# GraphSAGE layers of a four-network GNN: gamma, beta and the ReLU as one ScalarE activation instead of VectorE operations

## The diff under test

After the norm's multiply on VectorE, ScalarE computes relu(gamma * z + beta) in one activation. VectorE then only adds the residual; in layer 0 that sum takes the bias of the residual too. VectorE does the multiplies of both tiles of a round ahead of the two sums, where it finished one tile before the next. ScalarE's new operations stand behind both reciprocal square roots of the round.

```diff
-    sage = lambda i: norm(1 + i) + [f"scaled_norm{i}", f"added{i}"] + (["residual_mm", "relu"] if i == 0 else [])
+    sage = lambda i: norm(1 + i) + [f"relu{i}", f"added{i}"] + (["residual_mm"] if i == 0 else [])
@@ scalar
+            def sage_layer(ph, t, bs, i):
+                norm_of(ph, t, bs, 1 + i)
+                per_tile(ph, t, bs, f"relu{i}", [f"normed{1 + i}"],
+                         lambda b: fn(Z[b][:, :], Z[b][:, :], ACT.Relu, scale=bcol[f"g{i}"], bias=bcol[f"be{i}"]))
+
@@ scalar, chain and sage_phase
-                    norm_of(ph, t, bs, 1 + i)
+                    sage_layer(ph, t, bs, i)
@@ vector
             def sage_layer(ph, t, bs, i):
                 for b in bs:
                     norm_of(ph, t, [b], 1 + i, Z)
-                    wait(dve, ph, f"normed{1 + i}", t, b)
-                    v.tensor_scalar(Z[b][:, :], Z[b][:, :], bcol[f"g{i}"], bcol[f"be{i}"], ALU.mult, ALU.add)\
-                        .then_inc(sem_of(ph, "scaled_norm"), per(ph))
-
-                    wait(dve, ph, f"scaled_norm{i}", t, b)
+                for b in bs:
+                    wait(dve, ph, f"relu{i}", t, b)
                     if i == 0:
-                        v.tensor_scalar(Z[b][:, :], Z[b][:, :], 0.0, bcol["bres"], ALU.max, ALU.add)\
-                            .then_inc(sem_of(ph, "relu"), per(ph))
-                        wait(dve, ph, "relu", t, b)
                         wait(dve, ph, "residual_mm", t, b)
-                        op = v.tensor_tensor(Y[b][:, :], PB[b][:, :], Z[b][:, :], ALU.add)
+                        op = v.scalar_tensor_tensor(Y[b][:, :], PB[b][:, :], bcol["bres"], Z[b][:, :], ALU.add, ALU.add)
                     else:
-                        op = v.scalar_tensor_tensor(Y[b][:, :], Z[b][:, :], 0.0, Y[b][:, :], ALU.max, ALU.add)
+                        op = v.tensor_tensor(Y[b][:, :], Z[b][:, :], Y[b][:, :], ALU.add)
                     op.then_inc(sem_of(ph, "added"), per(ph))
```

## The computation

```python
def _layer_norm(h, g, b):
    mu = jnp.mean(h, axis=-1, keepdims=True)
    var = jnp.var(h, axis=-1, keepdims=True)
    return (h - mu) * jax.lax.rsqrt(var + EPS) * g + b
...
for i in range(3):
    residual = x @ w_res + b_res if i == 0 else x
    agg = segment_sum(x[edge_src], edge_dst) * inv_deg
    h = agg @ w_l[i] + b_l[i] + x @ w_r[i]
    h = jax.nn.relu(_layer_norm(h, gamma[i], beta[i]))
    x = h + residual
return x @ w_fc + b_fc
```

## Where the time went without the edit

| what | value |
|---|---|
| median of 3 runs | 5843.06 us (5840.74 to 5847.84) |
| the profiled execution's own time | 5845.62 us |
| its span | 5843.8 us |
| TensorE matmul (PE) busy | 4337.1 us, 74% |
| VectorE (DVE) busy | 3401.8 us, 58% |
| ScalarE (ACT) busy | 2803.6 us, 48% |
| GpSimd (POOL) busy | 2849.0 us, 49% |
| mean granted TensorE clock | 0.889 |
| chain that ended last, by engine | PE 50%, DVE 19%, issue 13%, POOL 10%, ACT 6% |

### Its profile

How to read it: one execution, slowest core, us unless ns; L and a number is a source line. 1 busy time by engine, 2 the same in 40 slices (tenths; PEclk the granted TensorE clock), 3 DMA queues, 4 the chain that set the end, 5 groups by cost and what they waited for, 6 DMA issues and landing times.

```text
span 5843.8 us, 55925 instructions
## 1 busy us (share of the span) xinstructions
PE 4337.1 (74%) x11377; PEld 1914.9 (33%) x11377; DVE 3401.8 (58%) x5155; ACT 2803.6 (48%) x4096; POOL 2849.0 (49%) x3238
## 2 busy tenths in 40 slices
PE   4898989887777776768788898777777878643442
PEld 2343334333323232323333343333333333221221
DVE  3665656566776767657687676565556565411110
ACT  2666666664555555545455555333444444421111
POOL 4777777755242432047464553333042221477776
PEclk9999999998888888889999999888889989876676
DMA  2111111112122121135354443232222221221111
GB/s 42 55 51 48 49 48 49 52 48 66 49 67 61 50 67 41 49 88 146 90 155 126 121 141 98 68 92 74 60 64 84 64 81 47 70 62 49 49 49 26
DMA packets 539036, 408.35 MB, mean 70 GB/s; under 512 B 362733, under 2 KB 365341, under 8 KB 538813
## 3 DMA queue, kind: packets, MB, share of 16 engines
q1 hardware_dynamic: 446788, 334.23, 18.6%
q0 software_dynamic: 89600, 71.67, 6.2%
q10 hardware_dynamic: 2444, 0.54, 0.0%
HBM read 236.48 MB, written 170.78 MB: 70 GB/s over the span
## 4 chain that ended last, share of the span: by engine, by line
PE 50%; DVE 19%; issue 13%; POOL 10%; ACT 6%; SPq 1%; DVEq 0%; DMA 0%; ACTq 0%; POOLq 0%
PE PA L434 22%; PE PB L425 14%; PE PB L434 7%; POOL rows L1449 6%; PE PA L458 3%; POOL out L1462 2%; DVE DN L949 2%; DVE AG L949 2%; PE PB L419 2%; DVE EF L949 2%; DVE R L888 2%; ACT R L652 1%; DVE Z L862 1%; DVE X L862 1%; DVE Z L869 1%
## 5 line engine op out<-in xcount | busy, mean ns | idle before, releaser
L1377 POOL DMA_INDIRECT rows<-table,gi x1000 | 976.9, 977 | 385.3 <-issue 283.5
L425 PE MATMUL PB<-R,mean_block 128*128 128x512 f32 x2022 | 1055.7, 637 | 145.8 <-ACT R L650 127.3
L650 ACT ACTIVATE R<-PA,bcent 128x512 f32<-128x512 f32 x1011 | 685.1, 687 | 930.2 <-PE PA L434 924.9
L652 ACT ACTIVATE R<-PB,eps 128x512 f32<-128x512 f32 x1011 | 694.6, 687 | 386.5 <-PE PB L425 386.5
L862 DVE SCALAR_TENSOR_TENSOR X<-PA,bcent,R 128x512 f32<-128x512 f32 x567 | 418.7, 749 | 774.2 <-ACT R L652 758.8
L1377 POOL DMA_INDIRECT rows<-in_x,gi x600 | 599.5, 999 | 216.0 <-issue 175.5
L434 PE MATMUL PA<-Y,wcentred 128*128 128x512 f32 x888 | 496.4, 660 | 217.0 <-DVE Y L880 187.1
L1324 POOL COPY gi<-src_slot 128x8 int32 (+1 forms) x125 | 30.4, 243 | 1203.1 <-PE PA L411 597.8
L425 PEld LDWEIGHTS PB<-R,mean_block 128*128 128x128 f32 x2022 | 337.4, 196 | 838.4 <-issue 610.8
L862 DVE SCALAR_TENSOR_TENSOR Z<-PA,bcent,R 128x512 f32<-128x512 f32 x444 | 331.2, 746 | 297.1 <-ACT R L652 295.5
L888 DVE SCALAR_TENSOR_TENSOR R<-PA,bias,R 128x512 f32<-128x512 f32 x296 | 218.2, 749 | 435.1 <-PE PA L458 302.2
(11 more groups left out here) (198 smaller groups left out, 7403.5 us busy)
## 6 DMA issues: line engine op xcount, KB each, us to landing
table<-rows_o SPq DMA_DIRECT2D x150, 256.0 KB
table<-rows_o SPq DMA_DIRECT2D x300, 128.0 KB
SAME<-same_d SPq DMA_DIRECT2D x150, 256.0 KB
X<-state SPq DMA_DIRECT2D x125, 256.0 KB
DEG<-inv_degree_d SPq DMA_DIRECT2D x100, 256.0 KB
rows<-in_x SPq DMA_DIRECT2D x98, 256.0 KB, 3.4
out<-rows_o SPq DMA_DIRECT2D x98, 256.0 KB, 2.4
rows<-table,gi POOLq DMA_INDIRECT x1400
```

The costliest lines, as they stand in the source:

```text
L425: mm(PB[b][:, :], mean_block[:, :], R[b][:, :], start=True, stop=True)\
L650: lambda b: fn(R[b][:, :], PA[b][:, :], ACT.Square, bias=bcent[:, c:c + 1]))
L652: lambda b: fn(R[b][:, :], PB[b][:, :], ACT.Abs_reciprocal_sqrt, bias=eps[:, :]))
L1377: g.indirect_dma_start(to[b][:, c * D:c * D + D], None, from_, column_of(gi[b], 8 * k + j))\
```

## A guess before measuring

The prediction took d0 to d5 as bound by latency, TensorE waiting for VectorE's sum, and src as nearly filled by TensorE. Minus 105 us and plus 55 us gave minus 50 us: 5793 us, range 5705 to 5875 us.

## Measured

Slower: a run takes 0.62% more time than it did.

The changed kernel takes 5881.33 us (median of four runs, 5880.84 to 5884.20) beside 5845.45 us for the kernel before on the same chip: ratio 1.0062, 95% interval 1.0044 to 1.0079. It is slower by about 36 us, where 50 us less was forecast.

A forecast was written before the change was run, and what follows sets the result against it.

The forecast's parts named there:

- Src is near TensorE's limit and loses about 55 us to ScalarE's activations: In src, where TensorE is busy 645 of 730 us, activations delay the next round's squares: plus 55 us.
- half of 1.38 us for each of 78 rounds: In src, 78 rounds take 1.38 us more of ScalarE each, 108 us; half was taken to show: plus 55 us.
- From d0 to d5 a round whose second sum is awaited gains 1.3 us, 105 us in all: From d0 to d5, some 70 waits gain 1.3 us each, 90 us, plus 15 us at VectorE's queue: minus 105 us.
- the 15 us that the prediction had put on VectorE's queue: From d0 to d5, some 15 us more are gained where VectorE's queue holds up its scans.
- ScalarE's price appears in src only: ScalarE's added work was charged in src alone, plus 55 us; the sum charged none from d0 to d5.
- The prediction's strongest way to the slower side: Activations wait for VectorE's multiplies, src shows all 108 us, d phases are delayed too: about 5890 us; slower had chance 0.26.
- the 108 us: In src, ScalarE's added work over 78 rounds at 1.38 us each, of which the forecast charged half.
- VectorE's relief is worth about 105 us: From d0 to d5, earlier second sums give 90 us and VectorE's queue ahead of its scans 15 us: minus 105 us.

## Looking back

### Why the prediction was wrong

The main cause of the slower kernel: the two activations hold ScalarE for 1.5 to 1.7 us of every GraphSAGE round, and outside src also while they wait for VectorE's multiply; ScalarE works in order between two of TensorE's products, so TensorE gets its operands later. Without the activations and their hand-over, and otherwise as changed, the kernel took 5738.83 us; with them 5881.33. This cost of 142.5 us is more than the 110 us by which VectorE's lighter rounds, without the activations, went below the kernel before. Put into the kernel before, with no wait and no reader, the same activations alone took src from 1323.9 to 1381.3 us, where the change took it to 1381.4.

Point by point:

- *Src is near TensorE's limit and loses about 55 us to ScalarE's activations.* This held: 57.5 us, nearly all of it in the 65 GraphSAGE rounds that follow another, which went from 4.95 to 5.82 us. The way to it was less exact, and the close number is in part luck: it took half of 1.38 us for each of 78 rounds, where the half was a guess, and an activation is 0.81 us, not 0.69 like the root. The operand that is new against the other activations is the scale, a column per partition, beside the bias: the tanh, which also reads SBUF and has the bias alone, takes 0.722 us, and this one 0.813; on half of the columns it takes 0.600. The Trainium skill, "ScalarE: Activation LUTs", What ACT_TABLE_LOAD costs, puts about 93 ns on each such pointer operand and 0.833 ns on each column. The rows here agree: 91 ns for the scale, and 0.83 ns a column between 256 and 512 columns.
- *From d0 to d5 a round whose second sum is awaited gains 1.3 us, 105 us in all.* This is the step that failed: it gave every wait of TensorE for the sum of layers 1 and 2 the price of a second tile's sum, read from one round of d3. These phases gained 21 us in the full change, and nothing (3755.6 beside 3752.2 us) when src kept the form of before. TensorE's wait for these sums fell only from 186.5 to 162.0 us. With each wait of before put to the sum that ended it, 39 of the 56 were for a round's first sum, 179.0 us in all, and 17 for the second, only 7.5 us in all. In the very round of d3 that the prediction used, root to root took 8.10 us before and 8.00 after. Its rows before, and then after:

```profile
3217.43 0.69 ACT L652 ACTIVATE R<-PB,eps 128x512 f32<-128x512 f32 x1 [1.02 <-PE PB L425]
...
3220.57 1.95 PE L434 MATMUL PA<-Y,wcentred 128*128 128x512 f32 x2 [2.36 <-DVE Y L880]
...
3222.89 1.69 PE L434 MATMUL PA<-Y,wcentred 128*128 128x512 f32 x2 [0.37 <-DVE Y L880]
...
3225.53 0.69 ACT L652 ACTIVATE R<-PB,eps 128x512 f32<-128x512 f32 x1 [0.17 <-PE PB L425]
```

```profile
3233.50 0.69 ACT L652 ACTIVATE R<-PB,eps 128x512 f32<-128x512 f32 x1 [0.48 <-PE PB L425]
...
3236.05 0.69 DVE L879 TENSOR_TENSOR Y<-Z,Y 128x512 f32<-128x512 f32 x1
...
3236.89 3.37 PE L434 MATMUL PA<-Y,wcentred 128*128 128x512 f32 x4 [2.62 <-DVE Y L879]
3236.92 0.69 DVE L879 TENSOR_TENSOR Y<-Z,Y 128x512 f32<-128x512 f32 x1 [0.17 <-ACT Z L657]
...
3241.50 0.69 ACT L652 ACTIVATE R<-PB,eps 128x512 f32<-128x512 f32 x1 [0.45 <-PE PB L425]
```

  The second sum ends at 3237.61, 4.11 us after the first root instead of 5.31, so 1.2 us sooner, much as forecast. But TensorE starts on the first tile's sum, and that comes 0.25 us later. After its idle time TensorE's four products ran at a granted clock of 0.56 on average, near the lower level of 1.2 GHz, and kept it busy for 3.4 to 3.5 us, before as after, so the second sum was needed only some 1.7 us after the first. Before, TensorE had waited 0.37 us for it, and that is all that an earlier second sum could win here. The row with these 0.37 us stood among those that the prediction rested on, and its idle time did not enter the sum. Busy time and clock (the column before the last two) over the four products, before and then after:

```profile
3220.50:3224.40 3.90, 3.46 (x4) 1.21 (x5) 2.02 (x3) 0.69 (x1) 2.83 (x3) 0.56 0.15 42
```

```profile
3236.90:3240.20 3.30, 3.30 (x5) 1.31 (x6) 0.69 (x1) 0.69 (x1) 2.55 (x3) 0.56 0.97 348
```

  In d0, where 163.0 of the 186.5 us lie, the round is another one. There the node tiles' multiplies stand behind the edge tiles' scans in VectorE's queue, and TensorE waits for the first sum (a round of d0, before):

```profile
1727.71 0.69 ACT L652 ACTIVATE R<-PB,eps 128x512 f32<-128x512 f32 x1 [0.48 <-PE PB L425]
...
1731.61 1.28 DVE L949 TENSOR_TENSOR_SCAN DEG<-SAME,carry,ones 64x512 f32<-64x512 f32 x1
1732.92 0.75 DVE L862 SCALAR_TENSOR_TENSOR Z<-PA,bcent,R 128x512 f32<-128x512 f32 x1
...
1735.27 2.04 PE L434 MATMUL PA<-Y,wcentred 128*128 128x512 f32 x2 [6.80 <-DVE Y L880]
```

  Here VectorE's relief did pay, by more than the 15 us that the prediction had put on VectorE's queue: the 26 GraphSAGE rounds of d0 that follow another went from 11.4 to 10.2 us, 31 us in all. Half of that was lost again in the 13 rounds right behind them, which went from 13.3 to 14.5 us (13.4 with the activations alone, which wait for nothing). There ScalarE stands in front of its activations until VectorE reaches the multiply, the edge tiles' exponentials stand behind them, and VectorE in turn waits for these; before, it did not. Both waits, in d0 after the change:

```profile
ACT Z L657 <- DVE Z L867: 72.8, 26, 4.5
...
DVE DC L1000 <- ACT DC L737: 28.3, 13, 2.2
```

- *ScalarE's price appears in src only.* This was the other half of the failure: the sum had no term for it in d0 to d5. TensorE's wait for squares grew from 96.1 to 161.2 us there too. With the activations alone it grew to 122.7, and these phases lost 20 us. The prediction's strongest way to the slower side, at 5890 us, had it, as "the d phases pay a like delay in the other stream's rounds". Its other part, that the activations wait for the multiplies in src and all of the 108 us shows there, did not come: in src ScalarE waited 2.5 us for them and the phase lost 57.5. So that its number is close is in part luck too.
- *VectorE's relief is worth about 105 us.* Without the activations the changed order and the lighter VectorE gave 110 us. The size is that of the forecast, but under another condition, no work between the multiply and the sum, and in another place: 67 us of it lie in d0. It doesn't confirm the sum that was made.

Two rival causes were that the order of ScalarE's work alone is at fault, and that the hand-over from VectorE to ScalarE and back is. Order alone isn't the cause: with ScalarE's squares put ahead of the previous round's activations in src, the kernel took 5879.77 us, and TensorE waited for late sums and roots instead. The hand-over has a share. It is small in src, where the activations lose as much without any wait; but with the activations on half the columns src gained only 14 us, since the second one then waited for VectorE's second multiply. From d0 to d5 ScalarE waited 133.7 us for multiplies. What stays open is why d0 to d5 took 21 us less in the full change and not when src kept the form of before. Some 9 us of it are five rounds of d0 without a GraphSAGE layer, 13.3 to 14.5 us before, which took 11.9 in the kernels that entered d0 late; the rest was not traced.

The Trainium skill, "Perfetto Trace Analysis", Optimizing Scalar/DVE Operations, holds that moving work from VectorE to ScalarE may make sense if VectorE is saturated. The traces agree with the condition: in src VectorE was busy 774 of 1324 us, and the move cost 57 us there; in d0 it was busy 847 of 1176 us, and the phase became 37 us shorter.

### What to carry to other kernels

An engine that is busy half of the time isn't free if its queue stands between two products of the engine that sets the pace. Before work is moved, list what stands behind the new operation in the receiving engine's order, and charge its time, and its wait for the hand-over, wherever that is awaited; here an engine that was 48% busy on average lost the kernel 57 us in one phase. Before a wait is priced, take it apart by phase and by tile: here most of it lay in another phase than the round that was read, and was for the first tile. And when only the second of two tiles comes sooner, read how long the consumer really stood in front of it: that idle time, 0.37 us in the round of d3, bounds the gain there, however much sooner the second result comes.

### What was not expected of the hardware

An activation from SBUF to SBUF with scale and bias columns takes 0.813 us on 128x512 f32, against 0.687 for one from PSUM with a bias column and 0.722 from SBUF with a bias column. Halving its columns saved 0.21 of 0.81 us. And in d3, after the change, TensorE's four products behind an idle time of 2.6 us ran at a mean granted clock of 0.56 and took 3.4 us, where the same four products one layer earlier, behind 0.17 us of idle time, took 1.96.
